# Expert weights split once into DRAM and experts run on 128-row tiles with moving weights

## The diff under test

The weights are split once for each expert. They are cut into 64 pieces of 128 x 1024; SyncE loads a piece, GpSimd casts it to its high part and subtracts to get the low part, and SyncE stores both in a DRAM tensor. 36 pieces go through between the context loads of batches 4 to 15 (three each); the loads of W_hc and W_bar, which stood ahead of the context loads, now come after these. The other 28 go through after the projection, ten before GpSimd's scatters and two after those of each batch. In the expert stage SyncE loads the 8 MB of an expert's split weights into one of two slots, when the expert that used the slot before has ended. A tile has 128 rows and there are 32; in both layers the tokens are stationary and 512 columns of weights move. The hidden layer is then not transposed, so TensorE transposes it, and the bias is added by VectorE. GpSimd issues the loads of rows. TensorE's order interleaves the first layer of one tile with the second of the tile before. The diff, cut:

```diff
 TOP = 2
-TR = 256
-TW = TR // P
+TR = P
 NT = (TOP * B * S + E * (TR - 1)) // TR
 NTE = -(-B * S // TR)
-W1_ORDER = (*range(0, FC, 2), *range(1, FC, 2))
 LIST = B * S + TR + 64
-CLEARS = 12
+CLEARS = 14
 CLEAR_ROWS = E * LIST // P // CLEARS
+
+
+HALF = FF // 2
+W1H, W1L, W2H, W2L = (i * KC * FF for i in range(4))
+SLOT = 4 * KC * FF
+XS = 4
+PIECE = FF
+PIECES = 2 * KC
+SPLITS = E * PIECES
+EARLY_FROM = 4
+EARLY_EACH = 3
+EARLY = (B - EARLY_FROM) * EARLY_EACH
+LATE_FIRST = 10
+LATE_EACH = 2
+RAWS, HIGHS = 3, 2
...
+        region_w = cursor[0]
+        wring = place("wring", [P, 2, SLOT], F32R)
...
-        b1_rows = nc.dram_tensor("b1_rows", [E, P, FC], F32).ap()
+        wsplit = nc.dram_tensor("wsplit", [E, P, SLOT], F32).ap()
...
-                for dst, part in ((W_hc, 0), (W_bar, 3)):
-                    sp.dma_start(dst[:, :, :], W_qv[part * D:(part + 1) * D, :].rearrange("(c p) n -> p c n", p=P)) \
-                        .then_inc(W_hc_loaded, 16)
...
-                with sp.Fori(1, B // 2 - 1) as i:
-                    load_ctx(2 * i, 0)
-                    load_ctx(2 * i + 1, 1)
-                load_ctx(B - 2, 0)
-                load_ctx(B - 1, 1)
+
+                def load_piece(g, raw):
+                    e, i, _ = split_piece(g)
+                    if i < KC:
+                        src = w1[e, i * P:(i + 1) * P, :]
+                        dst = raw[g % RAWS][:, :]
+                    else:
+                        f = 2 * (i - KC)
+                        src = w2[e, f * P:(f + 2) * P, :].rearrange("(f p) n -> p f n", p=P)
+                        dst = raw[g % RAWS][:, :].rearrange("p (f n) -> p f n", f=2)
+                    sp.dma_start(dst, src).then_inc(raw_loaded[g % RAWS], 16)
+
+                def store_piece(g, raw, high):
+
+                    e, _, at = split_piece(g)
+                    sp.wait_ge(high_cast, g + 1)
+                    sp.dma_start(wsplit[e, :, at:at + PIECE], high[g % HIGHS][:, :].bitcast(F32)) \
+                        .then_inc(high_stored[g % HIGHS], 16)
+                    at += W1L - W1H
+                    sp.wait_ge(low_made, g + 1)
+                    sp.dma_start(wsplit[e, :, at:at + PIECE], raw[g % RAWS][:, :]).then_inc(low_stored[g % RAWS], 16)
+
+                def pieces(first, end, stop, raw, high):
+
+                    for g in range(first, end):
+                        store_piece(g, raw, high)
+                        if g + 2 < stop:
+                            if g >= 1:
+                                sp.wait_ge(low_stored[(g + 2) % RAWS], ((g - 1) // RAWS + 1) * 16)
+                            load_piece(g + 2, raw)
+
+                for b in range(2, B):
+                    load_ctx(b, b % 2)
+                    if b == EARLY_FROM:
+                        sp.wait_ge(w_split, 2 * NS)
+                        for g in range(2):
+                            load_piece(g, early_raw)
+                    if b >= EARLY_FROM:
+                        g = (b - EARLY_FROM) * EARLY_EACH
+                        pieces(g, g + EARLY_EACH, EARLY, early_raw, early_high)
+
+                for i in range(HIGHS):
+                    sp.wait_ge(high_stored[i], len(range(i, EARLY, HIGHS)) * 16)
+                for i in range(RAWS):
+                    sp.wait_ge(low_stored[i], len(range(i, EARLY, RAWS)) * 16)
+                for dst, part in ((W_hc, 0), (W_bar, 3)):
+                    sp.dma_start(dst[:, :, :], W_qv[part * D:(part + 1) * D, :].rearrange("(c p) n -> p c n", p=P)) \
+                        .then_inc(W_hc_loaded, 16)
 
...
 
-                sp.wait_ge(w_split, 2 * NS)
+                sp.wait_ge(y_done, B)
                 sp.dma_start(wo[:, :, :], o_w[0:LAT, :].rearrange("(g p) n -> p g n", p=P)).then_inc(attw_loaded, 16)
 
-                sp.wait_ge(y_done, B)
                 sp.dma_start(v_b_b[:, :], v_b.partition_broadcast(S)).then_inc(attb_loaded, 16)
                 sp.dma_start(o_b_b[:, :], o_b.partition_broadcast(S)).then_inc(attb_loaded, 16)
 
-                sp.wait_ge(consts_loaded, N_CONSTS * 16)
-                sp.dma_start(b1_rows.rearrange("e p f -> p e f"), b1T[:, :, :]).then_inc(b1_stored, 16)
-                sp.wait_ge(b1_stored, 16)
+                for g in range(EARLY, EARLY + 2):
+                    load_piece(g, late_raw)
+
+                def load_slot(e):
+                    for at in (W1H, W2H):
+                        sp.dma_start(wring[:, e % 2, at:at + SLOT // 2].bitcast(F32), wsplit[e, :, at:at + SLOT // 2]) \
+                            .then_inc(ring_loaded, 16)
+
+                def load_slot_biases(e):
+                    sp.dma_start(b1_ring[:, e % 2, :], b1[e].partition_broadcast(P)).then_inc(ring_loaded, 16)
+                    sp.dma_start(b2_ring[:, e % 2, :], b2[e].partition_broadcast(P)).then_inc(ring_loaded, 16)
+
+                load_slot(0)
+                pieces(EARLY, SPLITS, SPLITS, late_raw, late_high)
 
                 sp.wait_ge(base_done, B)
                 sp.dma_start(total[P:P + B * S, :].rearrange("(b s) d -> s b d", b=B), x_all[:, :, :]) \
                     .then_inc(base_stored, 16)
                 sp.dma_start(total[0:P, :], zeros[:, :]).then_inc(base_stored, 16)
+                sp.wait_ge(base_stored, 32)
+                load_slot_biases(0)
+                sp.wait_ge(ring_loaded, 64)
+                sp.sem_inc(ring_ready, 1)
+
...
+                for e in range(1, E):
+                    if e >= 2:
+                        done = sp.value_load(plan_i[0:1, 3 * NT + e - 2:3 * NT + e - 1], min_val=1, max_val=NT)
+                        sp.wait_ge(y_sb, done)
+                    load_slot(e)
+                    load_slot_biases(e)
+                    sp.wait_ge(ring_loaded, (e + 1) * 64)
+                    sp.sem_inc(ring_ready, 1)
+
+                sp.wait_ge(added, NT * 16)
...
+            def split(g, raw, high):
+
+                pool.wait_ge(raw_loaded[g % RAWS], (g // RAWS + 1) * 16)
+                if g >= HIGHS:
+                    pool.wait_ge(high_stored[g % HIGHS], (g // HIGHS) * 16)
+                pool.tensor_copy(high[g % HIGHS][:, :], raw[g % RAWS][:, :]).then_inc(high_cast, 1)
+                pool.wait_ge(high_cast, g + 1)
+                pool.tensor_tensor(raw[g % RAWS][:, :], raw[g % RAWS][:, :], high[g % HIGHS][:, :].bitcast(F32),
+                                   ALU.subtract).then_inc(low_made, 1)
+
+            for g in range(EARLY):
+                split(g, early_raw, early_high)
...
+            late = EARLY + LATE_FIRST
+            for g in range(EARLY, late):
+                split(g, late_raw, late_high)
             pool.wait_ge(lists_cleared, (CLEARS + 1) * 16)
...
+                for g in range(late, min(late + LATE_EACH, SPLITS)):
+                    split(g, late_raw, late_high)
+                late = min(late + LATE_EACH, SPLITS)
...
+            def load_rows(t):
+                row = pool.value_load(plan_i[0:1, t:t + 1], min_val=0, max_val=E * LIST - TR)
+                if t >= XS:
+                    pool.wait_ge(xT_ps, t - XS + 1)
+                    pool.wait_ge(y_weighted, t - XS + 1)
+                pool.dma_start(xs[t % XS][:, :], lists[bass.ds(row, TR), :]).then_inc(xs_loaded[t % XS], 16)
+                pool.dma_start(item_t[t % XS][:, :], items[bass.ds(row, TR), :]).then_inc(items_loaded[t % XS], 16)
+
+            for t in range(XS - 1):
+                load_rows(t)
             pool.wait_ge(base_stored, 32)
             for t in range(NT):
-                for w in range(TW):
-                    pool.wait_ge(y_weighted, TW * t + w + 3)
-
-                    if t + w > 0:
-                        pool.wait_ge(added[1 - w], (t + w) * 16)
-                    pool.indirect_dma_start(total[:, :], bass.IndirectOffsetOnAxis(ap=row_i[t % 2][:, w, :], axis=0),
-                                            y_t[w][:, :], None, compute_op=ALU.add).then_inc(added[w], 16)
+                if t + XS - 1 < NT:
+                    load_rows(t + XS - 1)
+                pool.wait_ge(row_ready, t + 1)
+                pool.wait_ge(y_weighted, t + 1)
+
+                if t > 0:
+                    pool.wait_ge(added, t * 16)
+                pool.indirect_dma_start(total[:, :], bass.IndirectOffsetOnAxis(ap=row_i[t % 2][:, :], axis=0),
+                                        y_t[t % 2][:, :], None, compute_op=ALU.add).then_inc(added, 16)
...
             def rows_of(t):
 
-                pe.wait_ge(xs_loaded, (t + 1) * 16)
-                for w in range(TW):
-                    for c in range(KC):
-                        m = nc.tensor.transpose(bank[2 + w][:, c * P:(c + 1) * P], xs[:, w, c * P:(c + 1) * P],
-                                                ident[:, :])
-                    m.then_inc(xT_ps, 1)
+                pe.wait_ge(xs_loaded[t % XS], (t // XS + 1) * 16)
+                if t >= 2:
+                    pe.wait_ge(xTl_done, t - 1)
```

(169 more changed lines are left out.)

258 lines of the change are left out of this document (78 added, 180 removed).

## What the kernel has to compute

```python
def _L0_xattn_ref(encoder_hc, decoder_hq, ...):          # 16 x 100 x 512 rows attend to 16 x 722 x 512 rows
    Sim = (encoder_hc @ w1)[:, :, None] + (decoder_hq @ w2)[:, None, :] + jnp.einsum('bid,bjd->bij', encoder_hc * w3, decoder_hq) + b_sim[0]
    hq_hat = jnp.einsum('bij,bjd->bid', jax.nn.softmax(Sim, axis=2), decoder_hq)
    ...
    return feats @ W_qv + b_qv

def _L0_ffn_ref(hs, ...):
    ...                                                  # latent self-attention: mla_out, 16 x 100 x 512
    probs = jax.nn.softmax(mla_out @ router_w + router_b, axis=-1)
    topw, topi = jax.lax.top_k(probs, 2)                 # 2 of 8 experts for each token
    topw = topw / (topw.sum(-1, keepdims=True) + 1e-08)
    combine = jnp.sum(jax.nn.one_hot(topi, 8) * topw[..., None], axis=-2)
    h1 = gelu(jnp.einsum('bsd,edf->ebsf', mla_out, w1) + b1)     # w1: 8 x 512 x 1024
    h2 = jnp.einsum('ebsf,efd->ebsd', h1, w2) + b2               # w2: 8 x 1024 x 512
    return hs + 0.3 * jnp.einsum('bse,ebsd->bsd', combine, h2)

x = x + jnp.tanh(g_xattn[0]) * _L0_xattn_ref(_layernorm(x), ctx_1024, ...)
x = x + jnp.tanh(g_ffn[0]) * _L0_ffn_ref(_layernorm(x), ...)
```

## The kernel as it stood

| what | us |
|---|---|
| time, median of 3 runs (lowest to highest) | 1231.85 (1231.8 to 1236.76) |
| span of the profiled execution | 1229.1 |
| busy: TensorE / its weight loads / VectorE | 1102.5 / 956.7 / 897.3 |
| busy: ScalarE / GpSimd | 539.7 / 262.6 |
| matmuls of the first expert layer start, first and last tile | 742.5 to 1198.9 |

### One profiled run, no edit

How to read it: one execution, slowest core, us unless ns; L and a number is a source line. 1 busy time by engine, 2 the same in 40 slices (tenths; PEclk the granted TensorE clock), 3 DMA queues, 4 the chain that set the end, 5 groups by cost and what they waited for, 6 DMA issues and landing times.

```text
span 1229.1 us, 22060 instructions
## 1 busy us (share of the span) xinstructions
PE 1102.5 (90%) x7300; PEld 956.7 (78%) x7300; DVE 897.3 (73%) x2084; ACT 539.7 (44%) x1052; POOL 262.6 (21%) x219
## 2 busy tenths in 40 slices
PE   3598999987999989999999938999999999999993
PEld 3588888875666667788787727998998998999993
DVE  4555555544999986887888737888888888888881
ACT  1133344423666633322332305565565556556460
POOL 1160000003666630222222230111111111211111
PEclk8799999996999999999999958999999999999997
DMA  7643222216994000110001437867878877777854
GB/s 193 152 145 99 97 96 96 96 49 173 382 380 169 0 12 1 28 28 27 27 27 31 132 116 264 263 202 254 245 211 260 237 218 251 236 231 236 244 145 124
DMA packets 135919, 189.77 MB, mean 154 GB/s; under 512 B 35320, under 2 KB 59676, under 8 KB 135816
## 3 DMA queue, kind: packets, MB, share of 16 engines
q1 hardware_dynamic: 125384, 170.09, 41.9%
q0 software_dynamic: 10496, 19.18, 8.1%
HBM read 137.02 MB, written 55.49 MB: 157 GB/s over the span
## 4 chain that ended last, share of the span: by engine, by line
PE 66%; DVE 15%; SPq 5%; DMA 5%; issue 4%; ACT 1%; POOL 1%; DVEq 1%; ACTq 0%; POOLq 0%
PE bank L979 7%; PE bank L1171 6%; PE bank L1173 6%; PE bank L1172 6%; PE bank L1187 6%; PE bank L1189 6%; PE bank L1188 6%; PE bank L1063 4%; DMA ctx<-in_ctx_dram 4%; DVE Wel L1373 3%; PE bank L1137 2%; PE bank L1079 2%; PE bank L1040 2%; PE bank L1031 2%; PE pair L1023 2%
## 5 line engine op out<-in xcount | busy, mean ns | idle before, releaser
L1171 PE MATMUL bank<-mTh,w1l 128*128 128x256 f32 x640 | 182.3, 285 | 4.7 <-DVE w1l L1579 4.7
L1172 PE MATMUL bank<-mTl,w1h 128*128 128x256 f32 x640 | 182.2, 285 | 0.0
L1173 PE MATMUL bank<-mTh,w1h 128*128 128x256 f32 x640 | 182.2, 285 | 0.0
L708 POOL DMA_INDIRECT total<-y_t,row_i x40 | 66.6, 1665 | 419.6 <-DVE y_t L1606 407.2
L681 POOL TENSOR_TENSOR We<-We,W_hc 128x512 f32<-128x512 f32 x64 | 100.0, 1593 | 249.3 <-ACT We L783 249.3
L888 ACT ACTIVATE w2h<-raw 128x512 fp32r<-128x512 f32 x160 | 99.6, 623 | 110.0 <-PE bank L1189 108.1
L1171 PEld LDWEIGHTS bank<-mTh,w1l 128*128 128x128 f32 x640 | 124.0, 194 | 5.8 <-issue 5.1
L1187 PE MATMUL bank<-w2h,h1l 128*128 128x512 f32 x320 | 126.4, 395 | 0.0
L1189 PE MATMUL bank<-w2h,h1h 128*128 128x512 f32 x320 | 124.7, 390 | 0.0
L1172 PEld LDWEIGHTS bank<-mTl,w1h 128*128 128x128 f32 x640 | 124.0, 194 | 0.7
L1188 PE MATMUL bank<-w2l,h1h 128*128 128x512 f32 x320 | 124.5, 389 | 0.0
(11 more groups left out here) (205 smaller groups left out, 2355.8 us busy)
## 6 DMA issues: line engine op xcount, KB each, us to landing
raw<-in_L_ffn_w_dram SPq DMA_DIRECT2D x40, 1024.0 KB, 8.0
raw<-in_L_ffn_w_dram SPq DMA_DIRECT2D x20, 2048.0 KB, 9.3
lists<-zeros SPq DMA_DIRECT2D x12, 2560.0 KB, 21.5
ctx<-in_ctx_dram SPq DMA_DIRECT2D x32, 640.0 KB
xs<-lists SPq DMA_DIRECT2D x20, 512.0 KB, 8.4
b_t<-in_L_ffn_b_dram SPq DMA_DIRECT2D x20, 256.0 KB, 8.3
x_all<-in_x_dram SPq DMA_DIRECT2D x4, 800.0 KB
total<-x_all SPq DMA_DIRECT2D x1, 3200.0 KB
```

Source lines behind the costliest of these rows:

```text
L1171: nc.tensor.matmul(bank[f % 2][:, 0:TR], wl, mTh[p][:, c, :], start=(c == 0), stop=False)
L1172: nc.tensor.matmul(bank[f % 2][:, 0:TR], wh, mTl[p][:, c, :], start=False, stop=False)
L1173: m = nc.tensor.matmul(bank[f % 2][:, 0:TR], wh, mTh[p][:, c, :], start=False, stop=(c == KC - 1))
```

## Timing with the edit

Slower: a run takes 14.5% more time than it did.

The kernel after takes 1412.6 us (median of 4 runs, 1409.0 to 1414.95) against 1234.3 us for the kernel before in the same session: 1.1445 times as long, 95% interval 1.1416 to 1.1474. That is 178 us slower, where 1208 us had been forecast.

A forecast was written before the change was run, and what follows sets the result against it. TensorE was taken to bound the expert stage, busy 467.84 of 474 us. The terms summed to -75 + 54 = -21 us, and the forecast was 1208 us, range 1150 to 1265.

The forecast's parts named there:

- 75 us less in the experts: Expert stage: 32 tiles make 395 us against 474, about 75 us less, some 4 us of it the first tile's split.
- 54 more elsewhere: Stages before the experts and slot waits: +36 first-stage batches, about 8 late loads, 5 pieces between scatters, 5 slot waits.
- A tile of 128 rows takes 12.35 us, 32 of them 395: Expert stage, TensorE: 48 matmuls of 512 columns (11.0 us) and 12 transposes (1.3 us) per tile; 395 us against 474.
- Waits for a slot: Expert stage: waits for an 8 MB slot after an expert with a single tile, about 5 us.
- Pieces between GpSimd's scatters: Self-attention stage: the pieces between GpSimd's scatters add about 5 us.
- Three pieces per batch in the first stage: Context attention: 17.4 us of DMA per batch if packed without a gap; +3 us for twelve batches, +36.
- Late loads of the W_hc pair and of wo: Loads of the W_hc pair and of wo, now late, add about 8 us.
- its sum of -21: Whole kernel: -75 us in the experts plus 54 us of costs gives -21 us.
- The strongest case for slower: Stores ahead of context loads stretch twelve batches by 7 us each, uneven experts wait 20 us; near 1275 us; slower 0.32.

## Looking back

### Why the prediction was wrong

The main cause of the 178 us: the split was taken off two engines that had time to spare and paid for with waits of TensorE. With three sources of waits taken away (GpSimd's work on the pieces shrunk to 8 of 1024 columns, slots loaded in 2 KB rows, tokens dealt evenly) the kernel takes 1216.3 us in place of 1412.6, that is 0.989 of the kernel before; it leaves out most of the split and the router's choice.

The forecast added up 75 us less in the experts and 54 more elsewhere: 36 in the first stage, 8 for late loads, 5 for GpSimd's pieces in self-attention, 5 for slots. Measured, the experts cost 55 us more, the first stage 41, self-attention 70 and the passage to the experts 12. The step that failed is the price of the waits: those for slots and those behind GpSimd's pieces were put at 5 us each, those for a tile's rows at nothing.

- **A tile of 128 rows takes 12.35 us, 32 of them 395: right, and the gain is real.** VectorE's output additions of tiles that wait for nothing are 12.55 us apart, 32 of which are 402 us. With the waits taken away the stage was 405 us where it was 474 before the change. The 75 us less needed an expert stage without waits, and the waits below took them.
- **Waits for a slot, put at 5 us: 80.6 us.** The tokens are uneven: the experts have 1, 1, 1, 6, 10 and 1 tiles, and the last two 12 with the padding. A slot's 8 MB come in about 25 us, and the load starts only when the expert two back, which used the slot, has ended; TensorE has by then done the first layer of the next tile, so an expert with one tile covers nothing of the load, and three waits of about 27 us follow. With 3 or 4 tiles for every expert, and the slots loaded as before, all three vanished and the kernel took 1352.8 us. The forecast had named uneven experts only as a tail, with 20 us.
- **Loads of rows, not priced: 27.5 us in the expert stage and most of the 12 before it.** A tile's 256 KB land in 5 us, and in 18 to 22 beside a slot's load. With the slots loaded in rows of 2 KB in place of 32 KB they landed in 9.4 us at most, and the kernel took 1385.8 us. The DMA engines were as full in both (share 0.94 and more beside a slot's load); packets of over 8 KB fell from 2172 to 125. So it is the size of the slot's packets and not the amount of traffic; whether SyncE's 32 issues in place of two play a part was not tried. The Trainium skill has a rule for it (DMA: Bandwidth & Descriptors, Queues, rings and completion order): an engine takes turns between queues by whole packets. The trace agrees; how many descriptors the page puts in a packet, no run here shows.
- **Pieces between GpSimd's scatters, put at 5 us: 57 of the 70 us in self-attention.** The forecast asked only whether GpSimd had time; it had. But a VectorE instruction that reads two inputs from SBUF waits for the end of GpSimd's subtraction of 2.35 us: an addition of one column took 1.88 us, where its mean had been 0.14. Routing has such additions in every step, in front of TensorE's work; TensorE stood idle for 4.3 us and then ran four matmuls in 3.71 us that had taken 1.94. A step grew from 16.2 to 23.0 us, while GpSimd itself waited 11 us in each for VectorE. With GpSimd's work shrunk and all loads and stores kept, self-attention took 281 us in place of 338 (268 before the change) and the kernel 1347.9 us. The Trainium skill says it (SBUF — State Buffer, Who interferes with whom): VectorE instructions with two SBUF inputs contend with GpSimd instructions that read SBUF, and the ports that they share are an exclusive lock. The trace agrees: both additions end with the subtraction, and the additions of 400 columns that read one input from PSUM kept their mean of 0.57 us.
- **Three pieces per batch in the first stage, put at 36 us: 41 us, right.** The forecast worked out 17.4 us for a batch from the bytes at the rate of a full queue, and context loads were issued 17.5 us apart (14.6 before the change). With one piece per batch in place of three the stage ended at 292 us, not 326 (285 before). TensorE's waits for context loads were 41.8 us with three, 14.0 with one, 19.9 with none; the granted clock of the stage went from 0.95 to 0.88, and TensorE's own busy time rose by 21 us. With GpSimd's work on the pieces shrunk the stage ended 6 us earlier. The DMA engines are full while the pieces run (share 0.95 to 1.01 from 130 to 290 us, 0.45 to 0.60 with one piece), so the bytes set the step; a run with the same bytes in another order of SyncE's was not made.
- **Late loads of the W_hc pair and of wo, put at 8 us: about 1 us.** From the last matmul over the context to the first of self-attention it is 162 us after the change and 161 before. The TensorE instruction that waited for wo stood idle for 1.7 us.
- **The sums.** The forecast's own terms give 474 - 395 = 79 us off the experts, where it wrote 75, and its sum of -21 gives 1211 us from the time of 1232, where it wrote 1208. The rest of a tile's time, about 11.5 us in the forecast, is 11.8. None of it matters beside 178 us.
- **The range, 1150 to 1265 us, and its slow end.** The strongest case for slower had the right suspects (context loads, slots) with 1275 us, and put slots at 20 us, where they cost 80.6; it lacked the two that price one engine's work by what it does to another: GpSimd against VectorE, and a slot's load against a load of rows.

What stays open: about 13 us of self-attention that remain with GpSimd's work shrunk. About 10 of them lie in one step of 26.5 us, where the first scatter waits for ten pieces beside the load of slot 0; that was read from the trace and not tried.

### What to carry to other kernels

Work moved to an idle engine has to be priced in what it blocks, not in the time of that engine: look for instructions on the critical engines that wait for it, however short they are, and count the steps in which they meet. A ring of two buffers hides a load only if every user of a buffer lasts longer than a load; take the smallest group, here an expert with a single tile, and not the mean of four. And a bulk load with long rows can raise the latency of a small load beside it, here from 5 to 22 us, so a prefetch distance that suffices alone must be sized for the load beside the bulk.

### What the runs showed of the hardware that was not expected

- How short an instruction is did not limit its wait: additions of one and of eight columns took 1.88 and 2.25 us beside GpSimd's subtractions, 0.14 and 0.17 without. Instructions with a single tensor input were longer too: VectorE's scaling of 8 router columns took 653 ns on average, 232 before the change, and its comparison of 8 columns 467, 229 before; with GpSimd's work shrunk both were back at 232 and 229.
- Four pieces behind each scatter in place of two left the self-attention stage as long as it was (337 and 338 us), but by another wait: with four GpSimd was busy 23 to 26 of each 30 us, and VectorE waited 44.1 us for the scatters behind the pieces, 13.1 with two.
- Short waits cost twice. In stretches of 30 us of self-attention with pieces, behind the first long step, the granted clock was 0.82 to 0.89 (1.00 with GpSimd's work shrunk), and matmuls right behind a wait of 4.3 us ran at half their speed (3.71 against 1.94 us), that is at the lower of the two levels, 1.2 GHz. TensorE's busy time in that stage rose from 260.8 to 288.0 us, 27 of the 70 us that the stage grew. In the expert stage TensorE was busy 416.8 us at a clock of 0.89, and 403.8 at 0.99 for the same instructions.
- Loading a slot by 32 transfers with 2 KB rows in place of two with 32 KB rows made the longest wait for a slot 31.0 us in place of 27.2, and the longest landing time of a small load beside it 9.4 us in place of 22.4.
